# Expert 0's first weights loaded during the choice, positions split by rounding, and two small moves

### What is the reference?

```python
x = x + _layernorm(mixer(_layernorm(x)))
xn = xf / rms * norm_weight                    # xf: layernorm of x, 8192 x 512
logits = xn @ router_weight.T + router_bias    # 16 experts
probs = softmax(logits)
_, idx = top_k(logits.T, 512)                  # 512 tokens for each expert
xe = xn[idx]
h = gelu(einsum('ecd,efd->ecf', xe, fc1_weight) + fc1_bias)   # 2048 hidden
y = einsum('ecf,edf->ecd', h, fc2_weight) + fc2_bias
# y, weighted by its gates, is added to its tokens' rows, divided by the sum of
# the gates, normalised, and added to x
```

### What does the change do?

Expert 0's weight quarters 0 and 1 are loaded in the choice stage: their buffers and semaphores move from the expert stage to objects that live longer, and the expert stage loads quarters 2 and 3 only for that expert. Positions stay float32, are shifted by 8.5 in place of an integer count from 0, and are split by adding and subtracting 1.5 * 2^27, which rounds to multiples of 16; the iotas change to match (16, 32, ... and -7.5 ... 7.5, the latter with one more GpSimd operation). The matrix that sums the list's parts (`fold`) is made in the choice, while TensorE turns the positions. Of the mixer's last group two of four rows are normalised on VectorE. For expert 1, half of the one-hot work comes after expert 0's tokens are split.

```diff
@@ mixer, GpSimd: norms(b, g)
-                for t in range(GT):
+                for t in range(GT if group < GROUPS - 1 else GT // 2):
                     pool.tensor_scalar(xn[:, t], v[:, t], small[:, 4, t:t + 1], small[:, 6, t:t + 1],
                                        ALU.add, ALU.mult).then_inc(xn_ready, 1)
@@ mixer, VectorE
             x1_moments(GROUPS - 1)
+            dve.wait_ge(logits_ready, GROUPS)
+            dve.wait_ge(xn_out, 16 * (GROUPS - 1))
+            for t in range(GT // 2, GT):
+                dve.tensor_scalar(xn[:, t], v[:, t], small[:, 4, t:t + 1], small[:, 6, t:t + 1], ALU.add, ALU.mult
+                                  ).then_inc(xn_ready, 1)
+def quarters(fc1_weight, fc2_weight):
+    return (fc1_weight.rearrange("e (q n b) (i d) -> e q i b n d", q=4, b=BLK, i=DT),
+            fc2_weight.rearrange("e (n b) (q i f) -> e q i b n f", q=4, b=BLK, i=DT))
@@ choose, SyncE, behind the loads of b1n
+            w1v, w2v = quarters(fc1_weight, fc2_weight)
+            for q in range(2):
+                for part in range(DT):
+                    rows = slice(BLK * part, BLK * (part + 1))
+                    sp.dma_start(c.w1n[rows, q], w1v[0, q, part]).then_inc(c.w1_in[q], 16)
+                    sp.dma_start(c.w2n[rows, q], w2v[0, q, part]).then_inc(c.w2_in[q], 16)
             sp.wait_ge(probs_ready, 1)
@@ choose, GpSimd
-            for t, n in ((c.iota_hi, HI), (c.iota_lo, LO), (c.iota_tile, TILES)):
-                pool.iota(t[:], [[1, n]], base=0, channel_multiplier=0, allow_small_or_imprecise_dtypes=True).then_inc(iotas, 1)
+            for t, n, k in ((c.iota_hi, HI, LO), (c.iota_tile, TILES, 1)):
+                pool.iota(t[:], [[k, n]], base=k if k > 1 else 0, channel_multiplier=0, allow_small_or_imprecise_dtypes=True).then_inc(iotas, 1)
...
+            pool.iota(low_i[:], [[1, LO]], base=0, channel_multiplier=0, allow_small_or_imprecise_dtypes=True
                       ).then_inc(iotas, 1)
             pool.wait_ge(iotas, 10)
             own = Chain(pool, pool_own)
+            own.then(pool.tensor_scalar(c.iota_lo[:], low_i[:], 0.5 - LO / 2, 1.0, ALU.add, ALU.mult))
@@ choose, VectorE, at its end (TO_16 = 1.5 * 2 ** 27)
-            own.then(dve.tensor_copy(off[:], total))
-            own.then(dve.scalar_tensor_tensor(pos[:], count[:], off[:, 0:1], taken[:], ALU.add, ALU.mult))
-            dve.tensor_scalar(pos[:], pos[:], -1.0, None, ALU.add).then_inc(pos_ready, 1)
+            own.then(dve.tensor_scalar(off[:], total, LO / 2 - 0.5, None, ALU.add))
+            dve.scalar_tensor_tensor(pos[:], count[:], off[:, 0:1], taken[:], ALU.add, ALU.mult).then_inc(pos_ready, 1)
+            with nc.allow_low_precision(reason="ones and zeros"):
+                for r in range(DT):
+                    dve.tensor_reduce(c.fold[:, r], c.ident[:].rearrange("p (t h) -> p h t", h=HI), AX_X, ALU.add)
             dve.wait_ge(pos_turned, 1)
+            part_of = lambda t, b: t[:].rearrange("p e (j g) -> p e j g", g=G)[:, :, :, b * 4:b * 4 + 4]
+            at = [c.bank[2 + b][:].rearrange("p (g j e) -> p e j g", g=4, e=E) for b in range(2)]
             for b in range(2):
-                ins = dve.tensor_copy(pos_i[:, :, :, b * 4:b * 4 + 4],
-                                      c.bank[2 + b][:].rearrange("p (g j e) -> p e j g", g=4, e=E))
-            own.then(ins)
-            flat = lambda t: t[:].rearrange("p e j g -> p e (j g)")
-            own.then(dve.tensor_scalar(pos_d[:], pos_i[:], 4, None, ALU.arith_shift_right))
-            own.then(dve.tensor_copy(c.pos_hi[:], flat(pos_d)))
-            own.then(dve.tensor_scalar(pos_d[:], pos_i[:], LO - 1, None, ALU.bitwise_and))
-            own.then(dve.tensor_copy(c.pos_lo[:], flat(pos_d)))
+                dve.tensor_scalar(part_of(c.pos_hi, b), at[b], TO_16, TO_16, ALU.add, ALU.subtract).then_inc(high_made, 1)
+            for b in range(2):
+                dve.wait_ge(high_made, b + 1)
+                dve.tensor_tensor(part_of(c.pos_lo, b), at[b], part_of(c.pos_hi, b), ALU.subtract)
@@ experts, SyncE
-                    for q in range(4):
+                    for q in range(2 if first(e) else 0, 4):
@@ experts, VectorE, ahead of the loop
-            with nc.allow_low_precision(reason="ones and zeros"):
-                for r in range(DT):
-                    dve.tensor_reduce(fold[:, r], c.ident[:].rearrange("p (t h) -> p h t", t=TG), AX_X, ALU.add)
             for k in range(4):
                 one_hot(0, k)
...
-            for k in range(4):
+            for k in range(2):
                 one_hot(1, k)
             for d in range(DT):
                 dve.wait_ge(xe_head, d + 1)
                 dve.scalar_tensor_tensor(xet[1][:, 0, d], c.bank[d][:], c.nw[:, d:d + 1], f32(xet[0][:, 0, d]),
                                          ALU.mult, ALU.subtract).then_inc(xe_tail, 1)
+            for k in range(2, 4):
+                one_hot(1, k)
```

More of the change, by code:

```diff
@@ L129, in mixer_moe @@
         c.routing(ctx)
-        choose(nc, c, fc1_bias)
+        choose(nc, c, fc1_bias, fc1_weight, fc2_weight)
         experts(nc, c, fc1_weight, fc2_weight, fc2_bias, of)
@@ L147, in __init__ @@
         self.x_in = [ctx.enter_context(nc.semaphore(f"x_in{i}")) for i in range(GT)]
+        self.w1_in = [ctx.enter_context(nc.semaphore(f"w1_in{i}")) for i in range(2)]
+        self.w2_in = [ctx.enter_context(nc.semaphore(f"w2_in{i}")) for i in range(2)]
         self.x1_out, self.xn_out, self.acc_zeroed = (
@@ L182, in routing @@
         self.iota_p = sb("iota_p", [P, 1], F32)
+        self.fold = sb("fold", [P, DT, HI], BF16)
+        self.w1n = sb("w1n", [P, 2, DT * FT // 4, P], F32)
+        self.w2n = sb("w2n", [P, 2, DT * FT // 4, P], F32)
 def sems(nc, ctx, *names):
@@ L1081, in _, with choose @@
             x1_moments(GROUPS - 1)
-def choose(nc, c, fc1_bias):
+            dve.wait_ge(logits_ready, GROUPS)
[6 more added lines that the diff above has]
+            fc2_weight.rearrange("e (n b) (q i f) -> e q i b n f", q=4, b=BLK, i=DT))
+def choose(nc, c, fc1_bias, fc1_weight, fc2_weight):
     with ExitStack() as ctx:
@@ L1102, in choose @@
         part = sb("c_part", [P, 1], F16)
-        pos_i, pos_d = sb("c_pos_i", [P, E, SEG, G], I32), sb("c_pos_d", [P, E, SEG, G], I32)
         b1n = sb("c_b1n", [P, 2, P])
-        (iotas, highest, made, own_sem, loaded, shifted, exped, probs_ready, probs_out, pool_own, turned, counted, totalled, settled,
+        low_i = sb("c_low_i", [P, LO])
+        (iotas, high_made, highest, made, own_sem, loaded, shifted, exped, probs_ready, probs_out, pool_own, turned, counted, totalled, settled,
          pos_ready, pos_turned) = sems(
-            nc, ctx, *["c_" + n for n in "iotas highest made own loaded shifted exped probs_ready probs_out pool_own turned counted "
+            nc, ctx, *["c_" + n for n in "iotas high_made highest made own loaded shifted exped probs_ready probs_out pool_own turned counted "
                        "totalled settled pos_ready pos_turned".split()])
@@ L1111, in choose @@
         BITS = 31
+        TO_16 = 1.5 * 2 ** 27
         block = ctx.enter_context(nc.Block())
@@ L1136, in _ @@
             pool.memset(minus_one[:], -1.0).then_inc(iotas, 1)
-            for t, n in ((c.iota_hi, HI), (c.iota_lo, LO), (c.iota_tile, TILES)):
-                pool.iota(t[:], [[1, n]], base=0, channel_multiplier=0, allow_small_or_imprecise_dtypes=True).then_inc(iotas, 1)
+            for t, n, k in ((c.iota_hi, HI, LO), (c.iota_tile, TILES, 1)):
+                pool.iota(t[:], [[k, n]], base=k if k > 1 else 0, channel_multiplier=0, allow_small_or_imprecise_dtypes=True).then_inc(iotas, 1)
             pool.iota(c.iota_p[:], [[0, 1]], base=0, channel_multiplier=1, allow_small_or_imprecise_dtypes=True
+                      ).then_inc(iotas, 1)
+            pool.iota(low_i[:], [[1, LO]], base=0, channel_multiplier=0, allow_small_or_imprecise_dtypes=True
                       ).then_inc(iotas, 1)
@@ L1273, in experts @@
         NB = Q * P // BLK
-        w1n = sb("e_w1n", [P, 2, NB, P])
-        w2n = sb("e_w2n", [P, 2, NB, P])
+        w1n, w2n = c.w1n, c.w2n
         w1t = sb("e_w1t", [P, 2, DT * P])
@@ L1299, in experts @@
         TG = P // HI
-        fold = sb("e_fold", [P, DT, HI], BF16)
+        fold = c.fold
         blocks_out = sb("e_blocks_out", [P, 2 * LO], BF16)
@@ L1303, in experts @@
         low = sb("e_low", [P, LO])
-        names = ("started w1_in0 w1_in1 w2_in0 w2_in1 b2_in0 b2_in1 w_turned w1_head w1_tail w2_head w2_tail "
+        names = ("started b2_in0 b2_in1 w_turned w1_head w1_tail w2_head w2_tail "
                  "h_done h_ready h_head h_tail y_done y_read hot_eq hot list_done list_copied low_ready idx_ready "
@@ L1307, in experts @@
                  "normed summed given e_pool_own").split()
-        (started, w1_in0, w1_in1, w2_in0, w2_in1, b2_in0, b2_in1, w_turned, w1_head, w1_tail, w2_head, w2_tail,
```

(6 more changed lines are left out.)

### What did one profiled run look like?

How to read it: one execution, slowest core, us unless ns; L and a number is a source line. 1 busy time by engine, 2 the same in 40 slices (tenths; PEclk the granted TensorE clock), 3 DMA queues, 4 the chain that set the end, 5 groups by cost and what they waited for, 6 DMA issues and landing times.

```text
span 2327.9 us, 33290 instructions
## 1 busy us (share of the span) xinstructions
PE 2159.5 (93%) x10719; PEld 1735.9 (75%) x10719; DVE 1640.6 (70%) x3058; ACT 979.6 (42%) x1607; POOL 1096.1 (47%) x1337
## 2 busy tenths in 40 slices
PE   8989999999999116999999999999999999999996
PEld 5667777777777105888888888888888888888885
DVE  6845555555545696878878787878778777878775
ACT  5643333333232103444544545544545545444542
POOL 5635656565656502263463453453453453453523
PEclk9999999999999557999999999999999999999998
DMA  8752525353523208787887877877877877887870
GB/s 294 192 154 98 180 100 178 102 176 104 174 89 114 65 11 168 121 181 156 147 177 158 149 167 165 150 162 164 153 162 159 157 162 157 158 169 143 169 150 36
DMA packets 372457, 341.78 MB, mean 147 GB/s; under 512 B 33824, under 2 KB 298032, under 8 KB 371280
## 3 DMA queue, kind: packets, MB, share of 16 engines
q1 hardware_dynamic: 342352, 254.62, 50.7%
q0 software_dynamic: 27136, 84.41, 12.2%
q10 hardware_dynamic: 2816, 0.80, 0.2%
HBM read 237.92 MB, written 101.83 MB: 146 GB/s over the span
## 4 chain that ended last, share of the span: by engine, by line
PE 61%; DVE 1%; DMA 0%; issue 0%; POOL 0%; ACT 0%; POOLq 0%; DVEq 0%
PE bank L1364 60%; PE bank L1392 1%; DMA e_xe<-xn,e_idx 0%; PE bank L1357 0%; POOL out_dram L1733 0%; DVE e_both L1568 0%; DVE e_six L1594 0%; DVE e_hot_hi L1513 0%; DVE e_done L1603 0%; POOL e_xe L1760 0%; DVE e_done L1600 0%; DVE e_hot_tok L1520 0%; DVE e_fold L1607 0%; DVE e_hot_lo L1516 0%; DVE e_xet L1622 0%
## 5 line engine op out<-in xcount | busy, mean ns | idle before, releaser
L1364 PE MATMUL bank<-e_w,e_hr 128*128 128x512 f32 x3072 | 738.7, 390 | 0.0
L1364 PE MATMUL bank<-e_xet,e_w 128*128 128x512 f32 x3072 | 735.3, 389 | 1.7 <-DVE e_xet L1622 1.7
L1364 PEld LDWEIGHTS bank<-e_xet,e_w 128*128 128x128 f32 x3072 | 576.5, 188 | 121.6 <-issue 1.9
L1364 PEld LDWEIGHTS bank<-e_w,e_hr 128*128 128x128 f32 x3072 | 574.5, 188 | 118.3
L1434 ACT ACTIVATE e_h<-bank,b 128x512 f32<-128x512 f32 x256 | 176.5, 689 | 706.9 <-issue 492.9
L1496 DVE TENSOR_TENSOR e_hr<-e_h,e_hr 128x512 fp32r<-128x512 f32 x256 | 176.5, 690 | 303.0 <-ACT e_hr L1436 302.9
L824 PE MATMUL bank<-m_xt,w_in 128*128 128x512 f32 x1536 | 374.9, 400 | 1.4 <-DVE m_xt L1012 1.4
L1685 POOL DMA_INDIRECT e_xe<-xn,e_idx_part x240 | 276.1, 1151 | 144.9 <-issue 83.5
L824 PEld LDWEIGHTS bank<-m_xt,w_in 128*128 128x128 f32 x1536 | 286.9, 189 | 68.1 <-DVE m_xt L1012 1.8
L1704 POOL DMA_INDIRECT rows<-e_both,e_idx_acc x60 | 61.3, 1021 | 348.1 <-DVE e_both L1568 339.0
L824 PE MATMUL bank<-w_out,m_yr 128*128 128x512 f32 x768 | 191.2, 401 | 0.0
(11 more groups left out here) (278 smaller groups left out, 2310.7 us busy)
## 6 DMA issues: line engine op xcount, KB each, us to landing
e_w1n<-in_L_ffn_fc_weight_dram SPq DMA_DIRECT2D x256, 256.0 KB, 7.1
e_w2n<-in_L_ffn_fc_weight_dram SPq DMA_DIRECT2D x256, 256.0 KB, 7.7
xg<-in_L_attn_x_dram SPq DMA_DIRECT2D x32, 1024.0 KB, 8.7
rows<-m_zero SPq DMA_DIRECT2D x16, 1056.0 KB, 8.5
out_dram<-m_v SPq DMA_DIRECT2D x16, 1024.0 KB, 4.3
rows<-m_v SPq DMA_DIRECT2D x16, 1024.0 KB, 6.5
xn<-m_xn SPq DMA_DIRECT2D x16, 1024.0 KB, 5.3
toep<-decay SPq DMA_DIRECT2D x32, 276.0 KB, 6.9
```

The costliest lines, as they stand in the source:

```text
L1364: ins = pe.matmul(bank, w, m, start=first_mm and n == 0, stop=last_mm and n == len(ops) - 1)
```

### How fast was the old version?

| what | value |
|---|---|
| median of three runs | 2331.98 us |
| the profiled execution's own time | 2329.71 us |
| its span in the trace | 2327.9 us |
| TensorE matmul busy over the span | 2159.5 us (93%) |
| VectorE, ScalarE, GpSimd busy | 1640.6, 979.6, 1096.1 us |
| 757 to 871 us (end of mixer, choice): TensorE busy | 15.07 of 114 us, granted clock 0.53 |
| 925 to 960 us (expert 0 under way): TensorE busy | 35.00 of 35 us, granted clock 1.00 |

### What was expected?

A dependent chain from the mixer's last rows to expert 0's first tokens bounds the changed stretch; TensorE sets the pace from the first fc1 matmuls. Gains 4.5 + 6.2 = 10.7 us give 2321.3 us, range 2318.0 to 2325.5.

### Did it help?

New time over old: 0.9966, so close to no change.

The changed kernel takes 2324.61 us (median of six runs, 2322.1 to 2325.31); the kernel before took 2332.02 us beside it (median of six, 2330.16 to 2333.29). The ratio is 0.9966, with a 95% interval of 0.9953 to 0.9979: 7.4 us less.

The account below looks back on a forecast made before the run.

Parts of the forecast that it names:

- The four small pieces: Before the token fetch: mixer rows 1.2 us, dropped pass 0.7, split 1.5, list sums 1.1; together 4.5 us gained.
- Giving two of the mixer's last four rows to VectorE: End of the mixer: GpSimd's four rows take 3.03 us; moving two gains 1.2 us unless the engines hinder each other.
- The dropped pass that took one off the positions: Before the token fetch: the 0.69 us pass and a gap disappear, a gain of 0.7 us.
- The split of the positions: Behind the turn of the positions: casts and four passes, 4.2 us with gaps, become 2.7, a gain of 1.5 us.
- the list sums: Head of the expert stage: 1.19 us of sums fit under TensorE's turn of the positions, a gain of 1.1 us.
- The path by which the kernel would have become slower: Choice: arriving weights slow 31 counting passes by 0.5 us each, 15.5 us, to 2336.8 us; given little, slower by over 0.2% 0.03.
- The fetch: Expert 0's tokens: the last of four indirect loads lands in 3.4 us in place of 9.61, a gain of 6.2 us.
- start early and stay hidden: Weight transposes and splits, after weights load during the choice: begin early and stay hidden; no separate size given.
- The rival: Token fetch: needs its 9.61 us by itself, leaving only 4.5 us gained, 2327.5 us; no separate chance given.
- The size of an undisturbed landing: Token fetch: counted at 3.4 us, from indirect writes at the kernel's end taking 2.8 us with nothing else under way.
- The turn of the tokens: From the start of the tokens' turn on TensorE to the first fc1 matmul: forecast gain 0 us.

### Why was the prediction right on direction and range, and wrong on the fetch?

The prediction was 2321.3 us, in a range of 2318.0 to 2325.5; measured were 2324.61. Direction and range held; the gain was 7.4 us and not 10.7. That the time still lies in the range is owed to its width: the loss that made the difference was not foreseen in it. The main cause of the gain is that the chain from the last logits to expert 0's first fc1 matmul got 7.30 us shorter (125.49 to 118.19 us in the traces), and TensorE, which sets the pace from there on, took the same time to the end (1427.6 and 1427.9 us). Of these 7.30 us, 4.84 come from the small pieces ahead of the index (the list of rows to fetch) and 3.12 from the fetch of the first tokens, whose last load lands sooner because the weights are no longer in flight beside it; 0.66 were given back in the turn of the tokens on TensorE.

- **The four small pieces were forecast at 4.5 us and gave 4.84.** Giving two of the mixer's last four rows to VectorE gained 1.06 us (forecast 1.2). That VectorE would be faster on them unless the two engines hinder each other did not show: its two took 1.92 us, while GpSimd's two took 1.68 us beside them, against 3.03 us for GpSimd's four; whether they hinder each other was not tried. The dropped pass that took one off the positions gave 0.72 (0.7). The split of the positions, the list sums and the barrier between them gave 3.07 (2.6): the split took 2.49 us from its first pass to the end of its last in place of 4.20 (2.7 were forecast), the list sums, 1.11 us, vanished under TensorE's turn of the positions, and the barrier was passed 0.25 us more quickly, which was not in the forecast.
- **The weights in the choice did not slow the 31 counting passes.** Some ten of them run while the 4 MB arrive and take 1.28 us, as without, and the stretch from the choice's start to the positions is 80.88 us in both traces. The path by which the kernel would have become slower (0.5 us more for each pass) did not open.
- **The fetch was forecast to gain 6.2 us and gained 3.12. This is the step that failed**, and in it the sentence that the weights' transposes and splits on VectorE, with the weights there early, "start early and stay hidden". That the weights in flight had made the landing late was right: with only the weight loads put back behind the barrier the last load again landed 9.49 us after its issue began and the kernel took 2326.69 us. The rival, that the fetch needs its 9.61 us by itself, falls with this. The size of an undisturbed landing was right too: counted at 3.4 us, it is 3.54 and 3.65 us where nothing disturbs it. What was missed is that VectorE, until then idle for want of weights, now works beside GpSimd while that writes the loads. A subtraction of two SBUF tiles that has just begun makes a load's issue 1.5 us long in place of 1.01, and a 2.25 us comparison of two SBUF tiles makes it 3.09: the issue ends 0.88 to 0.89 us after the operation that was running when it began. A transpose, which reads one tile, adds nothing. The trace of the kernel before showed it already, at a later expert: a token load issued beside the same comparison took 2.38 us there. The four issues took 7.42 us in place of 4.36, which is 3.06 of the 3.1 us that are missing. Shown by taking it away: with the one-hot comparisons moved behind the tokens' split the fourth issue fell to 1.01 us and the kernel to 2322.45 us; with the subtractions held back as well all issues fell to the old pace, the fetch became another 0.87 us shorter and the kernel took 2320.2 us, 11.1 us below the kernel before.
- **The turn of the tokens was taken as unchanged and cost 0.66 us more**, because the granted clock rose later in it: it stood at 0.50 for the first 2.0 us of the turn and at 0.69 in the next 1.5 us before the change, and at 0.50 for the first 3.7 us after it. In the five profiles the stretch from the turn's start to the first fc1 matmul is 6.79 to 8.23 us, with the clock's rise in the middle of it, longest with the weight loads put back behind the barrier. What sets the moment stays open.

The Trainium skill, SBUF — State Buffer, section "Who interferes with whom", says that a VectorE instruction with two SBUF inputs contends with a GpSimd instruction that reads SBUF, its second input coming through the read interface the two share, and that one with at most one SBUF input outside the 2-port modes does not. This case's trace agrees: issues of 1.50 and 3.09 us beside the two-input operations, 1.01 us beside transposes. The same section tells of a probe in which `tensor_tensor` did not stall a DMA, and infers why: it takes only the read interface of the shared pair, and generating descriptors needs the write interface. These indirect loads, whose indices lie in SBUF, were stalled by `tensor_tensor`, and here the measurement decides. Whether it is the read of the indices that waits was not tried; that only the operation running at the start of an issue counts fits it.

### What carries over to other kernels?

When a transfer is moved away from a critical fetch, ask which engine was idle only because it waited for that transfer, and what it does once it no longer waits: here VectorE's newly early work took back half of what the quieter DMA queues gave. Then look in the trace for a place where those two pieces of work already run side by side: the later experts' loads had the price in them. Put VectorE operations that read two SBUF tiles behind indirect loads that something waits for; the transposes, which read one tile, could stay. A small memset with a semaphore behind the last load is enough. On top of the moved one-hot work it made the fetch 0.87 us shorter (9.81 to 8.94 us); the medians, 2322.45 and 2320.2 us, are further apart, with runs that overlap. Where the start of a span scatters by 3 us from run to run, a change of 0.3% is read from the stretch that it touches, step by step, and not from the difference of two spans.

### What did the runs show of the hardware?

- An indirect load's issue on GpSimd (1.01 us) beside a two-operand operation of VectorE that began 0.02 to 0.12 us earlier takes 1.44 to 1.51 us for a 128x512 float32 subtraction and 3.09 us for a 128x2048 bfloat16 comparison of 2.25 us: it ends 0.87 to 0.89 us after the operation's end. A subtraction that begins 0.25 us after the issue leaves it at 1.00 us.
- With the weights already in place the last of four indirect loads lands 3.5 to 3.7 us after its issue of 1.01 us begins; with 4 MB of weights in flight, 9.5 to 9.6 us.
- Two 128x512 float32 rows scaled on VectorE (1.92 us) while GpSimd does the same on two others (1.68 us) are no faster than on GpSimd; 4 MB landing in SBUF leave a 128x1024 counting pass of VectorE at 1.28 us.
